# The first batches of a graph and attention kernel written out in another order

### What does this kernel compute?

```python
h = relu(layernorm(x));  x = x + (adj @ h) @ w0 + b0
h = relu(layernorm(x))
q, k, v = h @ Wq + bq, h @ Wk + bk, h @ Wv + bv          # 8 heads of 32
s = q @ k.T / sqrt(32) + (1.0 - adj) * -1e9
x = x + softmax(s) @ v @ Wo + bo
```

### What was edited?

- Loads: the adjacency matrix is loaded from the queue of the other loads, second in it, and no longer from ScalarE's. Each weight has its own semaphore.
- Fill: it now also holds the work of step 0, and the steps begin at 1. The order is written out anew for every engine.
- Splits of batches 0, 1 and 2 (the operands yt, h1t, q and k): ScalarE casts the high part straight from the PSUM bank, and VectorE subtracts it from the same bank, with no copy in SBUF in between. The banks are those of scores, sums and transpositions that are not yet in use. The adjacency matrix is split in the same way.
- Weights: the low parts are all made on GpSimd, w0's too; the high parts on ScalarE; wk is no longer copied before its split.
- TensorE: `warm(n)` is n transpositions of the identity into a bank that nobody reads; 43 of them stand ahead of and between the first products (33 ahead of the first).
- The stacking of a batch's q and k into their score layout issues its first transfers once q is whole and k's high part is there.

The core of the diff (b, c, d, e, f are batches 0 to 4):

```diff
...
-            for n in range(0, B - 3):
+            for n in range(1, B - 3):
                 step(Batch(n), n)
...
             load_x(Batch(0))
+            load(adj_nat[:, :, :], rows(adj), adj_in)
             load(w_in[:, 0, :, :], feat(w0), w0_in)
             load(b0_bc[:, :], b0.partition_broadcast(P), b0_in)
             load_x(Batch(1))
-            load(w_in[:, 1, :, :], feat(wq), qk_w_in)
-            load(w_in[:, 2, :, :], feat(wk), qk_w_in)
+            load(w_in[:, 1, :, :], feat(wq), wq_in)
+            load(w_in[:, 2, :, :], feat(wk), wk_in)
...
-                wait(sp, qk_lo[1], b.count(1, 1))
+                wait(sp, qk_lo[0], b.count(1, 1))
+                wait(sp, qk_hi[1], b.count(1, 1))
                 for j in range(J):
                     for r in range(4):
+                        if j == 0 and r == 2:
+                            wait(sp, qk_lo[1], b.count(1, 1))
                         src = qk_s[HD * j:HD * (j + 1), p, :, :, :].rearrange("p t s n -> p (t s) n")
                         q_part, k_part = r % 2, 2 + r // 2
...
-                factors(first[0], 0, h0_f)
+                b, c, d, e, f = (Batch(u) for u in range(5))
+                power(b, 0, h0_f)
+                scaled(b, 0)
                 pool.wait_ge(b0_in, 16)
-                add_b0(first[0])
-                factors(first[1], 0, h0_f)
-                add_b0(first[1])
-                factors(first[2], 0, h0_f)
-                weight_low_part(0)
-                weight_low_part(1)
-                factors(first[0], 1, h1_ready)
+                add_b0(b)
+                w0_low_part()
+                shifted(c, 0)
+                power(c, 0, h0_f)
+                scaled(c, 0)
+                wk_low_part(0)
+                shifted(d, 0)
+                power(d, 0, h0_f)
+                scaled(d, 0)
...
+            def adj_low_part():
+                dve.wait_ge(adjt_hi, 1)
+                nc.vector.tensor_tensor(adj_t[:, LO], pt_ps[0][:, :, :], adj_t[:, HI].bitcast(f32),
+                                        ALU.subtract).then_inc(adjt_ready, 1)
...
+            def low_from_psum(b, parts, bank, hi_ready, lo_ready):
+                wait(dve, hi_ready, b.count(1, 1))
+                nc.vector.tensor_tensor(parts[:, LO], bank[:, :, :], parts[:, HI].bitcast(f32),
+                                        ALU.subtract).then_inc(lo_ready, 1)
+            def qk_low_from_psum(b, t, col, bank):
+                wait(dve, qk_hi[t], b.count(1, 1))
+                r = b.slot(2)
+                for g in range(G):
+                    part = slice(N * g, N * (g + 1))
+                    last = nc.vector.scalar_tensor_tensor(
+                        qk_s[:, r, t, LO, part], bank[:, g, :], col[:, g:g + 1],
+                        qk_s[:, r, t, HI, part].bitcast(f32), ALU.add, ALU.subtract)
+                last.then_inc(qk_lo[t], 1)
...
-                stats_x(first[0])
-                setup_adj()
-                split(first[0], h0_s, h0, h0_f, yt_mm, h0_hi, h0_lo)
-                stats_x(first[1])
-                setup_w0()
-                stats_x(first[2])
-                split(first[0], yt_s, yt, yt_f, out0_mm, yt_hi, yt_lo)
-                split(first[1], h0_s, h0, h0_f, yt_mm, h0_hi, h0_lo)
+                b, c, d, e, f = (Batch(u) for u in range(5))
+                stats_x(b)
+                gather(b, 0)
+                shifted(b, 0)
+                stats_x(c)
+                high_part(b, h0_s, h0, h0_f, yt_mm, h0_hi)
+                adj_low_part()
+                low_part(b, h0_s, h0, h0_hi, h0_lo)
+                gather(c, 0)
+                stats_x(d)
+                gather(d, 0)
+                setup_far()
+                low_from_psum(b, yt_s, d_ps[0], yt_hi, yt_lo)
+                bias_row()
+                high_part(c, h0_s, h0, h0_f, yt_mm, h0_hi)
+                low_part(c, h0_s, h0, h0_hi, h0_lo)
+                graph_residual(b, d_ps[1])
+                stats_x1(b)
+                gather(b, 1)
+                shifted(b, 1)
+                low_from_psum(c, yt_s, s_ps[0], yt_hi, yt_lo)
+                high_part(d, h0_s, h0, h0_f, yt_mm, h0_hi)
+                low_part(d, h0_s, h0, h0_hi, h0_lo)
+                stats_x(e)
+                gather(e, 0)
+                graph_residual(c, s_ps[1])
+                low_from_psum(b, h1t_s, pt_ps[0], h1t_hi, h1t_lo)
+                stats_x1(c)
+                gather(c, 1)
                 setup_biases()
-                graph_residual(first[0])
-                stats_x1(first[0])
-                split(first[1], yt_s, yt, yt_f, out0_mm, yt_hi, yt_lo)
-                split(first[2], h0_s, h0, h0_f, yt_mm, h0_hi, h0_lo)
...
+                low_from_psum(d, yt_s, s_ps[2], yt_hi, yt_lo)
+                scale_far()
+                qk_low_from_psum(b, 1, bk_col, d_ps[1])
+                qk_low_from_psum(b, 0, bqs, d_ps[0])
+                low_from_psum(c, h1t_s, pt_ps[0], h1t_hi, h1t_lo)
+                graph_residual(d, o_ps)
+                stats_x1(d)
+                gather(d, 1)
+                high_part(e, h0_s, h0, h0_f, yt_mm, h0_hi)
+                stats_x(f)
+                low_part(e, h0_s, h0, h0_hi, h0_lo)
+                dve.wait_ge(far_ready, 1)
+                find_min(b, 0, 0)
+                qk_low_from_psum(c, 1, bk_col, d_ps[0])
+                find_min(b, 0, 1)
+                high_part(d, h1t_s, h1t, h1t_f, v_mm, h1t_hi, H1T_FROM_PSUM)
+                gather(f, 0)
+                find_min(b, 0, 2)
+                qk_low_from_psum(c, 0, bqs, o_ps)
+                find_min(b, 0, 3)
+                find_min(b, 0, 4)
+                high_part(e, yt_s, yt, yt_f, out0_mm, yt_hi, YT_FROM_PSUM)
+                find_min(b, 0, 5)
+                move_probs(b, 3)
+                find_min(b, 0, 6)
+                qk_high_part(d, 0)
...
+            def adj_high_part():
+                act.wait_ge(adjt_mm, 1)
+                nc.scalar.activation(adj_t[:, HI], pt_ps[0][:, :, :], ACT.Copy).then_inc(adjt_hi, 1)
...
+            def wk_high_part():
+                act.wait_ge(wk_in, 16)
+                for k in range(K):
+                    last = nc.scalar.activation(wk_s[:, HI, k, :].rearrange("p (g j d) -> p g j d", g=G, j=J),
+                                                by_head(2, k), ACT.Copy)
+                last.then_inc(wk_hi, 1)
...
+            def high_from_psum(b, parts, bank, filled, used, hi_ready):
+                wait(act, filled, b.count(1, 1))
+                wait(act, used, b.count(1, 0))
+                nc.scalar.activation(parts[:, HI], bank[:, :, :], ACT.Copy).then_inc(hi_ready, 1)
+            def qk_high_from_psum(b, t, col, bank):
+                wait(act, qk_proj[t], b.count(1, 1))
+                for g in range(G):
+                    last = nc.scalar.activation(qk_s[:, b.slot(2), t, HI, N * g:N * (g + 1)], bank[:, g, :],
+                                                ACT.Identity, bias=col[:, g:g + 1])
+                last.then_inc(qk_hi[t], 1)
...
-                norm_x(first[0])
-                prepare_qk_weights()
-                move_yt(first[0], 1)
-                norm_x(first[1])
-                prepare_vo_weights()
-                move_yt(first[1], 1)
-                norm_x(first[2])
-                norm_x1(first[0])
-                move_h1t(first[0], 1)
-                move_yt(first[2], 0)
+                b, c, d, e, f = (Batch(u) for u in range(5))
+                norm_x(b)
+                adj_high_part()
+                w0_high_part()
+                scale_wq()
+                wk_high_part()
+                high_from_psum(b, yt_s, d_ps[0], yt_mm, out0_mm, yt_hi)
+                norm_x(c)
+                wv_high_part()
+                norm_x(d)
+                high_from_psum(c, yt_s, s_ps[0], yt_mm, out0_mm, yt_hi)
+                wq_high_part()
+                norm_x1(b)
+                high_from_psum(b, h1t_s, pt_ps[0], h1t_mm, v_mm, h1t_hi)
+                wo_high_part()
...
+            def warm(count):
+                pe.wait_ge(ident_ready, 1)
+                for _ in range(count):
+                    nc.tensor.transpose(s_ps[2][:, 0, 0:P], ident[:, :], ident[:, :])
...
-                first = [Batch(u) for u in range(3)]
+                b, c, d, e = (Batch(u) for u in range(4))
+                warm(10)
                 transpose_adj()
-                pe.wait_ge(adjt_ready, 1)
-                aggregate(first[0], 1)
+                warm(10)
+                pe.wait_ge(nb_done[0], 1)
+                warm(9)
+                pe.wait_ge(h0_hi, 1)
+                warm(4)
+                wait(pe, adjt_ready, 1)
+                aggregate(b, d_ps[0])
+                warm(5)
                 bias_product()
-                pe.wait_ge(w0_ready, 1)
-                graph_product(first[0], 0)
-                pe.wait_ge(yt_f, 1)
-                aggregate(first[1], 1)
```

(236 more changed lines are left out.)

167 lines of the change are left out of this document (69 added, 98 removed).

### What did one profiled run look like?

The page is one execution under the profiler, slowest core; times in us unless marked ns, Lnnn a source line. Parts: engine busy times, 40 slices in busy tenths (PEclk is TensorE's granted clock), DMA queues, the critical chain, the costliest instruction groups (busy, mean ns, idle before and its releaser), DMA issues.

```text
span 566.6 us, 17180 instructions
## 1 busy us (share of the span) xinstructions
PE 545.1 (96%) x5049; PEld 505.5 (89%) x5049; DVE 497.8 (88%) x1984; ACT 487.9 (86%) x1545; POOL 400.3 (71%) x512
## 2 busy tenths in 40 slices
PE   3788999999999999999999999999999999999997
PEld 3677899999999999999999999999999999999985
DVE  5787898888989888898988889998888898888997
ACT  4357998898889889888989898998988898898994
POOL 4854777877787787778777777778777877875410
PEclk9898999999999999999999999999999999999999
DMA  7048556686676678667667766666776666677682
GB/s 222 0 95 188 126 133 161 161 187 148 144 176 143 159 170 183 147 150 167 149 151 178 168 140 161 160 159 153 183 163 154 152 149 160 160 168 151 152 180 81
DMA packets 53116, 86.86 MB, mean 153 GB/s; under 512 B 10272, under 2 KB 12064, under 8 KB 53024
## 3 DMA queue, kind: packets, MB, share of 16 engines
q1 hardware_dynamic: 52880, 85.50, 65.6%
q10 hardware_dynamic: 144, 0.26, 0.1%
HBM read 10.23 MB, written 8.39 MB: 33 GB/s over the span
## 4 chain that ended last, share of the span: by engine, by line
PE 92%; DVE 3%; ACT 1%; issue 1%; POOL 1%; DMA 1%; DVEq 0%; POOLq 0%; ACTq 0%
PE d_ps L972 47%; PE pt_ps L1038 20%; PE s_ps L1026 12%; PE o_ps L1057 10%; PE d_ps L998 2%; DMA xt<-in_x_dram 1%; PE d_ps L1045 1%; DVE qk_s L475 0%; DVE s_ps L524 0%; ACT yt L804 0%; ACT h L790 0%; DVE h1t_s L461 0%; POOL rs L317 0%; ACT probs L833 0%; PE s_ps L1101 0%
## 5 line engine op out<-in xcount | busy, mean ns | idle before, releaser
L833 ACT ACTIVATE probs<-s_ps,nmax 128x256 f32<-128x256 f32 x512 | 238.1, 484 | 6.9 <-DVE nmax L524 3.5
L524 DVE CUSTOM_DVE_ANT_0 s_ps<-s_ps,far 128x256 f32<-128x256 f32 x512 | 205.6, 448 | 37.6 <-PE s_ps L1026 36.1
L1038 PE MATMUL pt_ps<-ident,probs 128*128 128x128 f32 x1024 | 149.0, 273 | 0.6 <-ACT probs L833 0.6
L843 ACT ACTIVATE probs_t<-pt_ps 128x512 f32<-128x512 f32 x160 | 98.2, 616 | 28.5 <-PE pt_ps L1038 27.7
L1038 PEld LDWEIGHTS pt_ps<-ident,probs 128*128 128x128 f32 x1024 | 117.2, 140 | 2.8 <-ACT probs L833 2.2
L1026 PE MATMUL s_ps<-qk_st 128*128 128x256 f32 x512 | 114.2, 306 | 1.6 <-ACT probs L833 1.6
L833 ACT ACTIVATION_READ_ACCUMULATOR probs<-s_ps,nmax 128x1 f32 x512 | 110.4, 216 | 0.0
L1026 PEld LDWEIGHTS s_ps<-qk_st 128*128 128x128 f32 x512 | 78.2, 191 | 13.9 <-issue 11.5
L307 POOL TENSOR_TENSOR attn_s<-attn,attn_s 128x512 fp32r<-128x512 f32 x31 | 43.4, 1401 | 65.5 <-DVE attn_s L455 65.5
L307 POOL TENSOR_TENSOR qk_s<-qk_f,qk_s 128x512 fp32r<-128x512 f32 x60 | 77.5, 1292 | 14.5 <-DVE qk_s L469 14.5
L307 POOL TENSOR_TENSOR h1t_s<-h1t,h1t_s 128x512 fp32r<-128x512 f32 x30 | 38.5, 1283 | 47.4 <-DVE h1t_s L455 47.4
(11 more groups left out here) (96 smaller groups left out, 997.5 us busy)
## 6 DMA issues: line engine op xcount, KB each, us to landing
qk_st<-qk_s SPq DMA_DIRECT2D x512, 128.0 KB, 2.5
xt<-in_x_dram SPq DMA_DIRECT2D x32, 256.0 KB, 3.2
out_dram<-x SPq DMA_DIRECT2D x31, 256.0 KB, 2.9
adj_nat<-in_adj_dram ACTq DMA_DIRECT2D x1, 256.0 KB, 3.8
w_in<-in_L_gnn_weight_dram SPq DMA_DIRECT2D x1, 256.0 KB, 3.9
w_in<-in_L_gnn_Wq_dram SPq DMA_DIRECT2D x1, 256.0 KB, 5.7
w_in<-in_L_gnn_Wk_dram SPq DMA_DIRECT2D x1, 256.0 KB, 6.7
w_in<-in_L_gnn_Wv_dram SPq DMA_DIRECT2D x1, 256.0 KB, 6.3
```

The lines of the kernel that those rows point to most:

```text
L524: last = nc.vector.tensor_tensor_reduce(bank[:, c, :], bank[:, c, :], far[:, c, :], 1.0, BIG, ALU.add, ALU.min, nmax[:, b.slot(2), h, c:c ...
L833: last = nc.scalar.activation(probs[:, h % 4, c, :], s_ps[h % S_BANKS][:, c, :], ACT.Exp, bias=nmax[:, b.slot(2), h, c:c + 1], scale=-1.0, ...
L843: nc.scalar.activation(probs_t[:, b.slot(2), h, :, :], pt_ps[h % 2][:, :, :], ACT.Copy).then_inc(pt_out[h % 2], 1)
L1038: last = nc.tensor.transpose(pt_ps[h % 2][:, d, P * c:P * (c + 1)], probs[:, h % 4, c, P * d:P * (d + 1)], ident[:, :])
```

### How long did it take before?

| | before |
|---|---|
| time, median of 3 | 568.11 us |
| profiled execution: its own time | 568.44 us |
| its span | 566.6 us |
| TensorE (matmul) busy | 545.1 us, 96% |
| VectorE busy | 497.8 us, 88% |
| ScalarE busy | 487.9 us, 86% |
| GpSimd busy | 400.3 us, 71% |
| share of TensorE in the chain of work that ended last | 92% |

### Did it help?

Faster: a run takes 0.87% less time than it did.

| | before | after |
|---|---|---|
| time, median | 568.04 us (5 runs, 566.36 to 568.16) | 562.45 us (5 runs, 561.44 to 563.82) |
| span of the profiled execution | 566.6 us | 560.7 us |

The ratio is 0.9913, with a 95% interval from 0.9891 to 0.9934: 5.6 us less by the medians, 5.9 us less by the two spans.

The account below looks back on a forecast made before the run. TensorE was taken to bound the kernel, with gains only ahead of about 55 us: 4.5 us of idle time plus 4 of speed less 0.5 for a later start, 8 us, so 568.1 - 8 = 560.1 us, range 555.8 to 564.4.

Parts of the forecast that it names:

- Idle time: TensorE idle 8.6 us from the first product at 10.20 us to 50.49 us; 4.5 us of it goes.
- may avoid: In the chains TensorE waits for, the new splits may avoid subtractions taking 1.65 us in place of 0.69.
- Speed: Ahead of about 55 us, three or four slow groups of twelve matmuls lose about 1.2 us each; 4 us gained.
- the identity transpositions fill the waits ahead of the first product, and fewer waits later should keep the speed: Early products on TensorE: the claimed source of the 4 us from three or four slow groups of matmuls.
- The first product: Start of TensorE's products: about 0.5 us later, as the adjacency's low part waits for ScalarE, which first normalises batch 0.
- Behind the fill: From 100 to 500 us TensorE is busy without a gap; the change leaves those steps alone, so no gain there.
- The other side: Hand-written step 0 starts the pipeline with ScalarE or VectorE behind; a new wait makes it 571 us; chance of slower 0.04.

### Why was the prediction right, and where it was not?

The change gains 5.6 us (568.04 to 562.45 us). 8 us were forecast, as the likeliest point of a range from 555.8 to 564.4. Direction and range held. In the two profiles the terms come to 4.0 us of idle time (4.5 forecast), 4.1 of speed (4) and 1.5 of a later start (0.5), 6.7 us in all where both kernels have done the same products, less 0.8 given back behind that place (nothing forecast): 5.9 us.

**The main cause is the split from PSUM.** ScalarE casts the high part straight from the PSUM bank and VectorE subtracts from that bank; the move to SBUF and the cast on VectorE fall away. With these splits alone in the old kernel it takes 563.27 us, against 567.55 us for the old kernel beside it; with them alone taken back, the changed kernel takes 568.33 us, against 567.73 us. So the new order, the written-out step 0, the loads on one queue and the identity transpositions together bring nothing that can be measured without them, and little on top of them: the ratio to the old kernel is 0.9923 (from 0.9896 to 0.9951) with the splits alone and 0.9913 (from 0.9891 to 0.9934) with everything.

**Idle time.** The forecast was that 4.5 us of TensorE's waits go. Up to the transposition of batch 0's reciprocal sums, where both kernels have done the same products, the idle time behind the first product fell from 8.82 to 4.78 us, by 4.0. Its mechanism was right in the main: with the splits taken back the idle time rose by 2.8 us again. With them alone in the old kernel it fell by only 1.6, so between 1.2 and 2.4 of the 4.0 us belong to the rest of the change, which didn't show in the time. The nine splits cost VectorE 6.9 us in place of 13.9 in the same order through SBUF; about half of that is the casts, half the time by which four instructions are longer beside a long GpSimd instruction. A subtraction of two SBUF operands took 1.82 us and a cast within SBUF 1.34 beside a working GpSimd, against 0.69 and 0.43 elsewhere; a subtraction with one operand in PSUM took 0.68 beside one. The Trainium skill says in "SBUF — State Buffer", section "SBUF: two separate sides", that VectorE and GpSimd share a pair of SBUF ports as an exclusive lock, which VectorE needs for a two-port copy, or for an instruction with two SBUF inputs while GpSimd reads SBUF. In "Who interferes with whom" the Trainium skill says that a VectorE instruction with at most one SBUF input outside those modes doesn't contend with GpSimd. These durations agree with both. The forecast said only that the splits "may avoid" the slow subtractions.

**Speed.** The forecast gave 4 us to faster groups of matmuls. TensorE's busy time up to the same place fell by 4.1 us: the size was right, in part by luck, as it was net of what the transpositions themselves took. Without them the busy time there was 39.8 us in place of 41.0. What failed is the step that named the source, "the identity transpositions fill the waits ahead of the first product, and fewer waits later should keep the speed": only its second half holds. Without the 43 transpositions the changed kernel takes 561.79 us, no longer than with them (562.45), and with them alone the old kernel takes 567.40 us (ratio 0.9994, from 0.9977 to 1.0012). In that kernel the first product took 1.66 us in place of 2.90, but the next, behind a wait of 2.02 us, took 2.90. With the splits alone, and no transposition, TensorE's busy time up to the same place was 40.9 us in place of 45.1 and the granted clock 1.00 throughout, the higher of its two levels (2.4 GHz), where the old kernel had 0.91 and 0.95, part of it at the lower (1.2 GHz). Over whole executions the granted clock was 0.998 to 1.000 in four with the splits alone and 0.987 to 0.997 in seven of the old kernel beside them. Shorter waits kept the clock here. So one cause feeds both terms, the speed wholly and the idle time in part.

**The first product.** It was to start 0.5 us later, because the adjacency's low part waits for ScalarE. It started 1.47 us later (11.67 us against 10.20), and for another reason. The adjacency's high part was there by 7.6 us. But VectorE's new order takes batch 1's statistics ahead of batch 0's split, so it stood until batch 1's load landed at 8.29 us, 3.45 us idle, and then its cast took 1.37 us in place of 0.43, beside GpSimd. With that one line moved behind the split the first product starts at 9.45 us, and the kernel takes 560.20 us (four executions, 558.88 to 562.20, so the further gain is likely but not shown). This is the term that was mis-sized, by 1 us.

**Behind the fill.** The forecast had the steps unchanged, and between 100 and 500 us they are. Yet 0.8 us of the 6.7 won at batch 0's sums are given back by the end: 0.4 in the first step behind them (17.00 us against 16.61) and 0.4 in the drain (16.5 us against 16.1), while the steps between take 469.8 us in both. With the statistics moved it is more: 504.4 us from there to the end, against 502.5 in the kernel before. Its first step takes 18.07 us, and TensorE waits 0.60 us in it for ScalarE's probabilities and 0.34 for GpSimd's low part of h1t. So a fill that ends earlier meets the other engines' work. In the drain TensorE waits 1.08 us for VectorE's attention output in place of 0.73, which is most of the 0.4; why VectorE comes later there stays open.

**The other side.** The strongest way to a loss was a new wait in the hand-written step because ScalarE gets more work early. No such wait came: from 57.41 to 100 us TensorE is busy 42.45 of 42.59 us.

### What carries over to other kernels?

Where VectorE and GpSimd work side by side on SBUF, let VectorE read one operand from PSUM if it is still there: that saves the move and takes the instruction out of the contention. Long waits on TensorE can cost twice, once as idle time and once in the speed of the next products, so shorten the chains rather than fill the gaps ahead of them with dummy work. In a hand-written order for an in-order engine, put nothing that waits for a later load ahead of work whose operands are there.

### What did the runs show of the hardware?

- A group of twelve matmuls took 2.90 us behind waits of 2.0, 2.6, 4.4 and 5.9 us, and 1.66 to 1.70 us behind waits of 0.7 to 1.6 us. It isn't a rule for each wait: one group behind a wait of 2.55 us took 1.67 us in the kernel before, and one behind a wait of 0.62 us took 2.90. The slow stretch can also begin late: with the splits through SBUF, the group behind a wait of 1.95 us took 1.94 us and the next one, without a wait, 2.76.
- The first product took 2.15 us in the changed kernel and 2.54 us in the same kernel with the splits through SBUF, though nothing ahead of it differs. The Trainium skill says in "TensorE: Matmul & The Clock Gate", section "Part 1: The HAM clock gate", that the number of slow matmuls at the start varies from run to run. These two durations agree with that but don't show it alone, as TensorE had also stood longer ahead of the last four transpositions in the second (3.22 against 2.67 us). The kernel before varied from 566.2 to 569.7 us in 19 runs, so single profiles can't settle a difference of 1 us.
- In the old kernel with the splits from PSUM, the granted clock from the first product on is 1.00, and yet that product took 2.90 us. So the granted clock alone doesn't show the slow start.
- Beside a long GpSimd instruction on SBUF, a cast of 128x512 within SBUF took up to 1.43 us (0.43 otherwise) and a subtraction of two SBUF operands up to 1.82 (0.69 otherwise).
